# Third query block's row maximum subtracted by ScalarE in nine of sixteen heads

## What was changed

In the nine heads of `BY_ACT`, the row maximum of block 2 is kept in f32, negated by VectorE after the reduction of block 1, and subtracted by ScalarE in SBUF, right after the shift of block 3. TensorE then transposes block 2 with no product behind it, as it does block 3, and within a group of tiles it takes the subtracted blocks last, block 3 ahead of block 2.

```diff
--- before.py
+++ after.py
@@ -54,6 +54,7 @@
 STAGES = 2 * GROUPS
 HALF = H // 2
 BY_POOL = (2, 6)
+BY_ACT = (1, 2, 5, 6, 9, 10, 12, 13, 14)
 KR = HD * TERMS
 FEAT = 2 * 16
 UPPER = P // 2
@@ -140,8 +141,8 @@
         probs = sb("probs", [P, 8 * CAUSAL])
         biased = sb("biased", [P, 2, CAUSAL])
         rowmax = sb("rowmax", [P, 2, NQ], bf16)
-        last_max = sb("last_max", [P, 2, 1])
-        neg_max = sb("neg_max", [P, 2, 1])
+        late_max = sb("late_max", [P, 2, 2])
+        neg_max = sb("neg_max", [P, 2, 2])
 
 
         vaug = sb("vaug", [P, NQ, H, W])
@@ -347,6 +348,8 @@
         scores_free = sem("scores_free")
         max_ready = sem("max_ready")
         shifted = sem("shifted")
+        third_max_ready = sem("third_max_ready")
+        third_shifted = sem("third_shifted")
         turned_ready = sem("turned_ready")
         turned_free = sem("turned_free")
         av_done = sem("av_done")
@@ -852,7 +855,11 @@
                 u, s = b * 16 + h, h % 2
                 act.wait_ge(max_ready, u + 1)
                 last = biased[:, s, OFF[NQ - 1]:CAUSAL]
-                act.activation(last, last, ACT.Identity, bias=neg_max[:, s, :]).then_inc(shifted, 1)
+                act.activation(last, last, ACT.Identity, bias=neg_max[:, s, 0:1]).then_inc(shifted, 1)
+                if h in BY_ACT:
+                    act.wait_ge(third_max_ready, b * len(BY_ACT) + BY_ACT.index(h) + 1)
+                    third = biased[:, s, OFF[2]:OFF[3]]
+                    act.activation(third, third, ACT.Identity, bias=neg_max[:, s, 1:2]).then_inc(third_shifted, 1)
 
             def y_copy(b, pair):
                 act.wait_ge(av_done, b * 4 + 2 * pair + 2 + 2)
@@ -1142,13 +1149,18 @@
                     last = V.tensor_tensor_reduce(
                         out=biased[:, s, OFF[i]:OFF[i] + n], in0=score_bank[k][:, c0:c0 + n],
                         in1=bias_v[:, head_of(h), OFF[i]:OFF[i] + n], scale=1.0, scalar=MASKED, op0=ALU.add, op1=ALU.max,
-                        accum_out=rowmax[:, s, i:i + 1] if i < NQ - 1 else last_max[:, s, :])
+                        accum_out=late_max[:, s, 0:1] if i == NQ - 1 else
+                        late_max[:, s, 1:2] if i == 2 and h in BY_ACT else rowmax[:, s, i:i + 1])
                     if i != 1:
                         last.then_inc(scores_free, 1)
                     if i == 2:
                         dve.wait_ge(scores_free, u * 3 + 4)
-                        V.tensor_scalar(neg_max[:, s, :], last_max[:, s, :], -1.0, None, ALU.mult)\
+                        V.tensor_scalar(neg_max[:, s, 0:1], late_max[:, s, 0:1], -1.0, None, ALU.mult)\
                          .then_inc(max_ready, 1)
+                    if i == 1 and h in BY_ACT:
+                        dve.wait_ge(scores_free, u * 3 + 5)
+                        V.tensor_scalar(neg_max[:, s, 1:2], late_max[:, s, 1:2], -1.0, None, ALU.mult)\
+                         .then_inc(third_max_ready, 1)
 
             def make_mods(job):
 
@@ -1492,6 +1504,14 @@
                     if i != 1:
                         last.then_inc(scores_ready, 1)
 
+            def shifted_rows(h):
+                return (2, NQ - 1) if h in BY_ACT else (NQ - 1,)
+
+            def order(h, i0):
+
+                return [i for i in range(i0, NQ) if i not in shifted_rows(h)] +\
+                    [i for i in reversed(shifted_rows(h)) if i >= i0]
+
             def turn(b, h):
 
                 u, s = b * 16 + h, h % 2
@@ -1499,13 +1519,15 @@
                 for k, blocks in enumerate(BANKS):
                     pe.wait_ge(turned_free, u * 3 + k + 1)
                     for j, i0, c0 in blocks:
-                        for i in range(i0, NQ):
+                        for i in order(h, i0):
                             dst = turned_bank[k][:, c0 + (i - i0) * P:c0 + (i - i0) * P + P]
                             if k == 0 and i == NQ - 1:
                                 pe.wait_ge(shifted, u + 1)
+                            if k == 0 and i == 2 and h in BY_ACT:
+                                pe.wait_ge(third_shifted, b * len(BY_ACT) + BY_ACT.index(h) + 1)
                             last = mm(dst, biased[:, s, OFF[i] + j * P:OFF[i] + j * P + P], ident[:, :],
-                                      is_transpose=True, start=True, stop=(i == NQ - 1))
-                            if i < NQ - 1:
+                                      is_transpose=True, start=True, stop=(i in shifted_rows(h)))
+                            if i not in shifted_rows(h):
                                 last = mm(dst, rowmax[:, s, i:i + 1].to_broadcast([P, P]), neg_ident[:, :],
                                           start=False, stop=True)
                     last.then_inc(turned_ready, 1)
```

## The computation

```python
B, T, C = x.shape            # 8, 512, 128
H = N_HEAD; hd = C // H      # 16, 8
bias = fire_bias(T, w1, b1, w2, b2, c_param, L_multiplier)   # -inf above the diagonal
att = jnp.einsum('bhqd,bhkd->bhqk', q, k) * scale + bias
att = jax.nn.softmax(att, axis=-1)
y = jnp.einsum('bhqk,bhkd->bhqd', att, v)
```

## Baseline

| what | before |
|---|---|
| time, median of 3 | 667.34 us |
| profiled execution: its time, its span | 669.39 us, 667.6 us |
| TensorE products busy, share of the span | 586.9 us, 88% |
| VectorE busy | 435.0 us, 65% |
| ScalarE busy | 395.2 us, 59% |
| `turn`: transposes (L1506), count and busy | 1280, 219.5 us |
| `turn`: products of the row maximum (L1509) | 768, 151.1 us |
| `shift` (L855) | 128, 92.5 us, 723 ns each |
| mean granted TensorE clock, share of full speed | 0.959 |

### Its profile

How to read it: one execution, slowest core, us unless ns; L and a number is a source line. 1 busy time by engine, 2 the same in 40 slices (tenths; PEclk the granted TensorE clock), 3 DMA queues, 4 the chain that set the end, 5 groups by cost and what they waited for, 6 DMA issues and landing times.

```text
span 667.6 us, 17149 instructions
## 1 busy us (share of the span) xinstructions
PE 586.9 (88%) x5165; PEld 383.7 (57%) x5166; DVE 435.0 (65%) x1829; ACT 395.2 (59%) x781; POOL 275.4 (41%) x350
## 2 busy tenths in 40 slices
PE   2975358999999999999999999999999699999970
PEld 0322135666666667676667676667665456666650
DVE  6889237676778768668668668667675364554543
ACT  5986025776767777677677778677674122444430
POOL 5466300730760740650660660660343320555550
PEclk9989759999999999999999999999999799999995
DMA  2598931541553533533533433534718752233308
GB/s 53 111 202 209 222 105 51 168 164 65 179 153 114 171 127 104 171 125 110 171 115 115 165 123 118 153 121 137 221 52 216 228 184 79 83 102 100 105 17 251
DMA packets 75484, 91.16 MB, mean 137 GB/s; under 512 B 10495, under 2 KB 59393, under 8 KB 75436
## 3 DMA queue, kind: packets, MB, share of 16 engines
q1 hardware_dynamic: 71628, 82.14, 42.6%
q0 software_dynamic: 3808, 8.43, 3.6%
HBM read 53.26 MB, written 27.77 MB: 121 GB/s over the span
## 4 chain that ended last, share of the span: by engine, by line
PE 67%; DVE 9%; issue 7%; DMA 6%; POOL 5%; SPq 2%; ACT 1%; DVEq 0%; POOLq 0%
PE turned_bank L1506 21%; PE y_bank L1523 10%; PE score_bank L1490 8%; PE score_bank L1760 6%; PE turned_bank L1509 5%; DMA xt<-in_L_attn_x_dram 2%; DMA bias<-biased 2%; PE misc L1470 2%; PE turned_bank L1697 2%; DVE probs L1283 2%; PE misc L1458 2%; DVE biased L1294 2%; PE turned_bank L1767 1%; POOL routed_out L819 1%; PE misc L1777 1%
## 5 line engine op out<-in xcount | busy, mean ns | idle before, releaser
L1142 DVE CUSTOM_DVE_ANT_0 biased<-score_bank,bias 128x512 f32<-128x512 f32 (+3 forms) x512 | 227.8, 486 | 93.0 <-PE score_bank L1490 56.7
L848 ACT ACTIVATE probs<-turned_bank 128x512 f32<-128x512 f32 (+1 forms) x384 | 182.5, 525 | 95.4 <-PE turned_bank L1506 95.4
L1506 PE MATMUL turned_bank<-ident,biased 128*128 128x128 f32 x1280 | 219.5, 284 | 0.2 <-ACT biased L855 0.2
L1506 PEld LDWEIGHTS turned_bank<-ident,biased 128*128 128x128 f32 x1280 | 156.9, 141 | 32.4 <-issue 19.9
L1509 PE MATMUL turned_bank<-neg_ident,rowmax 128*128 128x128 bf16 x768 | 151.1, 220 | 0.0
L855 ACT ACTIVATE biased<-biased,neg_max 128x512 f32<-128x512 f32 x128 | 92.5, 723 | 24.3 <-DVE neg_max L1150 24.2
L1490 PE MATMUL score_bank<-kf,qf 48*128 48x512 bf16 (+3 forms) x512 | 72.2, 305 | 23.6 <-DMA kf<-feature_terms 17.1
L1509 PEld LDWEIGHTS turned_bank<-neg_ident,rowmax 128*128 128x128 bf16 x768 | 85.1, 111 | 0.0
L1523 PE MATMUL y_bank<-probs,vaug 128*32 128x512 f32 (+3 forms) x1024 | 82.0, 438 | 0.2 <-ACT probs L848 0.2
L1490 PEld LDWEIGHTS score_bank<-kf,qf 48*128 48x128 bf16 x512 | 27.9, 94 | 79.1 <-issue 33.4
L819 POOL DMA_INDIRECT routed_out<-biased,bias x47 | 45.9, 978 | 58.7 <-issue 29.5
(11 more groups left out here) (224 smaller groups left out, 827.6 us busy)
## 6 DMA issues: line engine op xcount, KB each, us to landing
qf<-feature_terms SPq DMA_DIRECT2D x64, 192.0 KB
kf<-feature_terms SPq DMA_DIRECT2D x64, 192.0 KB
bias<-biased SPq DMA_DIRECT2D x10, 640.0 KB, 6.4
feature_terms<-parts SPq DMA_DIRECT2D x16, 384.0 KB, 4.2
bias<-sorted_rows SPq DMA_DIRECT2D x47, 128.5 KB, 2.1
feature_terms<-parts SPq DMA_DIRECT2D x16, 256.0 KB, 4.4
bias<-_L_ffn_gate_up_proj_dram SPq DMA_DIRECT2D x16, 256.0 KB, 5.5
bias<-later SPq DMA_DIRECT2D x6, 640.0 KB, 5.6
```

Of the source, the lines that this page charges most:

```text
L848: act.activation(probs[:, c0:c0 + n], turned_bank[k][:, 0:n], ACT.Exp).then_inc(turned_free, 1)
L1142: last = V.tensor_tensor_reduce(out=biased[:, s, OFF[i]:OFF[i] + n], in0=score_bank[k][:, c0:c0 + n], in1=bias_v[:, head_of(h), OFF[i]:OFF ...
L1506: last = mm(dst, biased[:, s, OFF[i] + j * P:OFF[i] + j * P + P], ident[:, :], is_transpose=True, start=True, stop=(i == NQ - 1))
```

## On the chip

Slower: a run takes 1.4% more time than it did.

| | before | after |
|---|---|---|
| time, median of 4 runs each | 666.96 us (664.94 to 668.42) | 675.87 us (673.44 to 682.46) |
| ratio after to before, 95% interval | | 1.0138 (1.01 to 1.0177) |
| profiled execution: its time, its span | 669.39 us, 667.6 us | 682.46 us, 680.7 us |
| products of the row maximum in `turn`, count and busy | 768, 151.1 us | 552, 112.5 us |
| mean granted TensorE clock, share of full speed | 0.959 | 0.942 |

The kernel became slower by 1.4%. The profiled execution is the slowest of the four, so its span exaggerates the loss; the places of the loss are what is read from it. First the page of the kernel after: busy time with share and count, the time slices, and the costliest groups that answer to the table of before.

A forecast was written before the change was run, and what follows sets the result against it. In mid-attention it took TensorE as nearly always busy, heads paced by its products or VectorE's row maxima. 1.02 - 0.14 - 0.1 = 0.8 us a batch, times eight 6.4 us, gave 667.3 to 661 us, range 656.5 to 666.

The forecast's parts named there:

- Sum: 1.02 - 0.14 - 0.1 = 0.8 us a batch: Whole kernel: gain of six heads, less added VectorE issue and head 12's loss; times eight batches 6.4 us.
- The one price that it gave the added VectorE instructions: One more small VectorE operation, 0.07 us of issue, on the path in two places: 0.14 us a batch.
- The gain of 0.06 us for each product removed: Third query block on TensorE: each row-maximum product behind a transpose worth 0.06 us, three make 0.17 us a head.
- Which heads keep their gain: Heads 1, 2, 5, 9, 13 and 14, where TensorE sets the pace: 6 x 0.17 = 1.02 us a batch.
- Head 6, given as next to nothing for VectorE's sake: Head 6, bound by VectorE right behind its turn, was to keep next to nothing of the gain.
- Head 9, which was counted: Head 9, taken as paced by TensorE, was to keep its gain of 0.17 us.
- Head 10 was given as next to nothing: Head 10, bound by VectorE right behind its turn, was to keep next to nothing of the gain.
- Head 12's late second pass: Head 12: ScalarE's second pass ends too late; a 0.4 us wait makes its gain a loss of 0.1 us or more.
- The strongest way to the other side: ScalarE, in order, delays exponentials and transposes in four more heads by 0.4 us: 12.8 us, 674 us; slower overall 0.11.

The follow-up runs named there:

- one that ended 5 short: The kernel after, but with all heads in the first two batches done as before; no idle instructions added: 682.70 us, ratio 1.0217.

## Afterwards

### Why the prediction was wrong

The prediction was 661 us, and the kernel took 675.87 us, 8.9 us more than before. The main cause is instruction fetch on VectorE. Its loop over the batches grew from 333 to 351 instructions and moved by 18, and since then it has been loaded anew in every turn. Shown from both sides: the kernel before, with 40 idle VectorE instructions ahead of the loop, went from 667.09 to 678.68 us; the kernel after, with 98 of them, which by the estimate put the loop back inside three blocks of 128 instructions, went from 675.87 to 662.60 us. The fetches in the loop came and went with the time.

- Step that failed: "Sum: 1.02 - 0.14 - 0.1 = 0.8 us a batch". It has terms for the work that each engine gains or loses and none for the length and the place of VectorE's program. The one price that it gave the added VectorE instructions, 0.14 us a batch, was that of running them.
- What the missing term weighs: 13.3 us, the kernel after against the same with 98 idle instructions. In the traces the four turns of the loop from the first branch back to the end take 214.6 us against 202.9 us, 11.7 us more. At the four branches VectorE gives out no instruction for 2.3 to 2.5 us instead of 0.7 us, and TensorE runs dry. The turn of 52.6 us, which has no half clock, is 1.9 us above the 50.7 us without fetches. The other three, where TensorE had 3.4 us at half clock some 6 us behind the branch, are 1.2 to 1.5 us longer still.
- Outside of these turns the profiled execution lost 2.0 us ahead of the first branch back and 2.7 us behind the last turn, against that of the kernel with 98 idle instructions. It has 3.4 us at half clock in each part, at 107.3 and at 499.9 us. Their cause is open: a stretch like the first, at 106.5 us, is also in the kernel without head 12, which has no fetch in the loop.
- The Trainium skill, Runtime: NRT & Kernel Launch, section Instruction fetch mechanics, says that a taken branch whose target isn't in the current window makes the sequencer fetch the target first. The trace agrees as far as it goes: behind the branch come a fetch and 2.3 to 2.5 us without an instruction. The same section gives blocks of 16 KiB or 256 instructions; VectorE's packets here are 8 KB and come about 128 instructions apart, and the measurement decides.
- The gain of 0.06 us for each product removed, and 0.8 us a batch in all: nearly right in sum, and partly by luck. With 98 idle instructions and no fetch in the loop a batch took 0.64 us less than before, and the kernel 4.5 us less than its own before. The heads other than 12 gained more than forecast, 1.06 us against 1.02 - 0.14 = 0.88, and head 12 lost more, 0.41 us against 0.1.
- Which heads keep their gain, taken from one shift of ScalarE to the next, with 98 idle instructions against before: heads 1 to 3 took 0.38 us less together, heads 5 to 7 0.34 us, and 13 to 15 0.40 us. Head 6, given as next to nothing for VectorE's sake, took 0.18 us less, and head 5 0.13 us. Head 9, which was counted, kept none: the score products behind its turn now waited 0.20 us for VectorE's maxima, where before they waited for none, so there VectorE took over the pace. Head 10 was given as next to nothing, and there a batch lost 0.06 us; the score products behind its turn waited 0.70 us for VectorE instead of 0.23 us.
- Head 12's late second pass: right in kind, and too small. A net loss of 0.1 us or more was forecast. Taking the head out, with no fetch in the loop in either kernel, gained 0.35 us a batch by the traces and 2.5 us in time.
- The strongest way to the other side was named as ScalarE's order delaying four more heads, for 674 us. The number came near the measured one and the cause did not: with no fetch in the loop all nine heads' passes are there, and the kernel takes 662.60 us. A time that agrees proves no mechanism.

### What to carry to other kernels

In a kernel with a loop on the engines, added instructions can have a price apart from their run time. Look in the profile of before for instruction packets in the later turns of the loop. Here there were none, and a few more instructions, in the loop or ahead of it, brought five in each turn. When a change behaves unlike its sum, look at the first instruction behind each branch, and move the loop by idle instructions as a test, with some room for what is read ahead.

### What the runs showed of the hardware

- VectorE's instructions come in packets of 8 KB. Loops that touched three blocks of 128 by the estimate, and ended 17 or more instructions short of the third one's end, were not loaded again from 251 to 446 us; those that touched four had 17 packets in these 195 us, and so had one that ended 5 short, with the longest gap behind the branch, 3.5 to 4.1 us without an instruction.
- Where one fetch stood at the branch back, VectorE gave out no instruction for 2.3 to 3.1 us. VectorE wasn't the busiest engine, at 65%, and still set the time there, since the next scores need the banks that it frees: their weight load waited 1.17 us for it.
- A short lack of work cost TensorE more than its length. It was busy for 3.02 of the 4.00 us behind the branch, and then, some 6 us behind it and busy again, had 3.4 us at half clock; such a turn took 53.8 to 54.1 us, and the one without half clock 52.6 us. Eight products with the values took 1.94 us at half clock, where before they take 1.07 us.
